# Three-layer graph network on one core: in the edge sums of phase B, where TensorE loads its register offsets

**Profile.** How to read it: one execution, slowest core, us unless ns; L and a number is a source line. 1 busy time by engine, 2 the same in 40 slices (tenths; PEclk the granted TensorE clock), 3 DMA queues, 4 the chain that set the end, 5 groups by cost and what they waited for, 6 DMA issues and landing times.

```text
span 9283.4 us, 202668 instructions
## 1 busy us (share of the span) xinstructions
PE 5733.2 (62%) x43629; PEld 5184.2 (56%) x43630; DVE 6889.0 (74%) x29195; ACT 3519.9 (38%) x8507; POOL 6080.2 (65%) x6294
## 2 busy tenths in 40 slices
PE   3135555555558886555555557887555555556886
PEld 1135555555558885555555557886555555556886
DVE  8877777777768887777777777887777777777888
ACT  0023223222237773222232225775232222324775
POOL 0017777777766656777777776665777777776664
PEclk7565555555559996555555558998555555556998
DMA  1014444444455554444444446554444444445554
GB/s 23 0 55 127 124 125 125 126 124 125 124 137 173 172 165 130 124 126 125 126 123 124 126 125 167 172 172 141 125 126 125 123 124 125 126 125 148 173 173 134
DMA packets 1077460, 1190.46 MB, mean 128 GB/s; under 512 B 643604, under 2 KB 647732, under 8 KB 1077428
## 3 DMA queue, kind: packets, MB, share of 16 engines
q1 hardware_dynamic: 877748, 821.70, 29.2%
q0 software_dynamic: 199680, 368.45, 16.9%
HBM read 827.22 MB, written 362.34 MB: 128 GB/s over the span
## 4 chain that ended last, share of the span: by engine, by line
POOL 43%; issue 24%; PE 18%; DVE 10%; ACT 2%; DVEq 2%; DMA 1%; ACTq 0%; POOLq 0%; SPq 0%
POOL got L524 22%; POOL k_hot L524 11%; POOL g_hot L524 10%; PE bank L550 10%; PE bank L683 3%; DVE acc L944 2%; DVE acc L945 2%; DVE p_all L1116 2%; PE bank L651 1%; ACT k_x L816 1%; DVE acc L1131 1%; PE bank L688 1%; PE bank L608 1%; PE bank L599 1%; PE bank L574 1%
## 5 line engine op out<-in xcount | busy, mean ns | idle before, releaser
L651 PE MATMUL bank<-p_all,onehot_t 128*128 x10032 | 2301.4, 424 | 1758.5 <-issue 1743.7
L651 PEld LDWEIGHTS bank<-p_all,onehot_t 128*128 128x128 f32 x10032 | 2186.6, 330 | 1809.5 <-issue 1809.5
L524 POOL DMA_INDIRECT got<-qx_table,index x2496 | 2368.2, 949 | 784.9 <-issue 781.5
L537 POOL DMA_INDIRECT got<-y_table,index x1248 | 1323.9, 1061 | 844.9 <-issue 431.6
L796 ACT ACTIVATE small<-small 128x8 f32<-128x8 f32 x624 | 130.2, 209 | 3788.7 <-DVE small L1078 3779.4
L524 POOL DMA_INDIRECT k_hot<-qx_table,index x1248 | 1177.7, 944 | 394.2 <-issue 377.8
L524 POOL DMA_INDIRECT g_hot<-qx_table,index x1248 | 1181.2, 946 | 380.3 <-issue 379.4
L550 PE MATMUL bank<-mask,onehots 128*128 128x3 bf16 x4992 | 669.5, 184 | 964.9 <-DVE mask L1089 964.6
L1116 DVE SCALAR_TENSOR_TENSOR p_all<-iota_b,col_hi,bank 128x104 f32<-128x104 bf16 x3768 | 953.4, 316 | 363.7 <-PE bank L683 358.6
L550 PEld LDWEIGHTS bank<-mask,onehots 128*128 128x128 bf16 x4992 | 516.4, 104 | 1228.5 <-issue 1124.0
L1054 DVE TENSOR_SCALAR onehots<-iota_b,rows_b 128x128 bf16<-128x128 bf16 x5016 | 905.6, 287 | 36.4
(11 more groups left out here) (168 smaller groups left out, 8966.5 us busy)
## 6 DMA issues: line engine op xcount, KB each, us to landing
onehot_t<-look_hot SPq DMA_DIRECT2D x474, 256.0 KB
k_x<-col_rows SPq DMA_DIRECT2D x318, 256.0 KB, 3.4
row_hot<-onehots SPq DMA_DIRECT2D x312, 256.0 KB
kept_x<-got SPq DMA_DIRECT2D x312, 256.0 KB, 3.1
look_hot<-k_x SPq DMA_DIRECT2D x312, 256.0 KB, 2.1
k_x<-kept_x SPq DMA_DIRECT2D x312, 256.0 KB
look_new<-row_hot SPq DMA_DIRECT2D x159, 256.0 KB
look_new<-col_rows SPq DMA_DIRECT2D x156, 256.0 KB
```

Source lines behind the costliest of these rows:

```text
L524: pool.indirect_dma_start(got[j][:, k, :], None, qx_table, bass.IndirectOffsetOnAxis(ap=index[j][:, k:k + 1], axis=0)).then_inc(a_got[j], 16)
L537: pool.indirect_dma_start(got[j][:, k, 0:HID], None, y_table, bass.IndirectOffsetOnAxis(ap=index[j][:, k:k + 1], axis=0)).then_inc(g_got[j ...
L651: last = mm(bank_p[h][:, k, :], onehot_t[h][:, k, :], p_all[:, ds(ids[k], 1), :].rearrange("p o d -> p (o d)"), start=True, stop=True)
```

**Old kernel.**

| what | value |
|---|---|
| time, median of 3 | 9294.84 us (9285.13 to 9298.75) |
| profiled execution, its own time | 9285.18 us |
| profiled execution, span | 9283.4 us |
| busy share of the span: PE, DVE, ACT, POOL | 62%, 74%, 38%, 65% |
| stretch 2900 to 3500 us (mostly phase B of the first layer), busy: PE, DVE, ACT, POOL | 531.56, 480.00, 428.02, 355.84 us of 600 |
| granted TensorE clock in that stretch | 0.99 |

**Task.**

```python
# x: 12500 x 64 float32; 200000 edges (row = src, col = dst)
for l in range(3):
    f1 = relu(x[row] @ nb_W[l] + nb_b[l])
    f2 = relu(x[col] @ self_W[l] + self_b[l])
    h = relu(concatenate([f1, f2], axis=1) @ att1_W[l] + att1_b[l])
    log_alpha = (h @ att2_W[l] + att2_b[l])[:, 0]
    mask = clip(sigmoid(log_alpha) * (ZETA - GAMMA) + GAMMA, 0.0, 1.0)
    rowsum = segment_sum(mask, row, num_segments=n) + 1e-06
    d_inv_sqrt = clip(rowsum ** (-0.5), 0.0, 10.0)
    vals = mask * d_inv_sqrt[row] * d_inv_sqrt[col]
    x = segment_sum(vals[:, None] * x[col], row, num_segments=n)     # phase B
    out = out + x
return layernorm(x_in + out)
```

**Modification.** TensorE gets a second set of 8 registers. `sum_edges` now reads the offsets of the sum that comes next right after it has cleared its bank, ahead of its waits for data, into the set that it doesn't use itself; nothing is loaded behind its products. The sums into banks 0 and 3 use set 0, those into banks 1 and 2 set 1. Products, waits and semaphores stay as they are.

```diff
-            spot = [pe.alloc_register(f"pe_spot{k}") for k in range(U)]
+            spot = [[pe.alloc_register(f"pe_spot{h}_{k}") for k in range(U)] for h in range(2)]
...
-                def load_spots(g):
-                    pe.load(spot, spot_of[0:1, ds(g * U, U)])
-
-                def sum_edges(to, hot, rows, there, ready, half, after):
+                def load_spots(h, g):
+                    pe.load(spot[h], spot_of[0:1, ds(g * U, U)])
+
+                def sum_edges(to, hot, rows, there, ready, half, h, after):
 
                     clear(to)
+
+                    load_spots(1 - h, after)
                     pe.wait_ge(*there)
                     for k in range(U):
-                        at = pe.snap(spot[k], min_val=0, max_val=U - 1)
+                        at = pe.snap(spot[h][k], min_val=0, max_val=U - 1)
                         if k % (U // 2) == 0:
                             pe.wait_ge(ready, half + (k // (U // 2) + 1))
                         last = plus(to[:, ds(at * HID, HID)], hot[:, k, :], rows[:, k, 0:HID])
-
-                    load_spots(after)
                     return last
...
-                load_spots(0)
+                load_spots(0, 0)
...
                         sum_edges(bank[i], k_hot[i], k_x[i], there, k_xs, (l * K_STEPS + k) * 2,
-                                  b * 4 + (1, 3, 4)[i]).then_inc(k_o[i], 1)
+                                  (0, 1, 1)[i], b * 4 + (1, 3, 4)[i]).then_inc(k_o[i], 1)
                         pick_rows(b, i + 2)
                         if i == 1:
                             pe.wait_ge(g_acc, m)
-                            sum_edges(bank[3], g_hot, g_x, (g_w, m + 1), g_xs, m * 2, b * 4 + 2).then_inc(g_o, 1)
+                            sum_edges(bank[3], g_hot, g_x, (g_w, m + 1), g_xs, m * 2, 0, b * 4 + 2).then_inc(g_o, 1)
```

**Estimate beforehand.** TensorE was taken to set the pace in phase B. Closing bank 1's gap gains 59 us and the load ahead of bank 3 costs 34 us: 25 us less, 9270 us, range 9234 to 9300 us.

**After the run.** Change in run time: -0.39%.

The changed kernel takes 9256.63 us (median of 8, 9253.75 to 9260.94), the kernel before 9293.58 us (median of 8): a ratio of 0.9961, 95% interval 0.995 to 0.9972. That is 37 us less. The profiled execution has a span of 9246.3 us, for 9283.4 us before, also 37 us less; so the two traces can be compared line by line. In them each float32 product stands as two MATMULs, so the 8 products of a sum are `x16`.

What follows compares the result with a forecast made beforehand.

Steps and rivals of the forecast that it cites:

- The gap behind bank 0: TensorE idle 0.40 us ahead of the pick after the sum into bank 0; closing it only lengthens bank 1's wait, worth nothing.
- The gap behind bank 1: TensorE idle 0.38 us ahead of the pick after the sum into bank 1; counts in full, 156 x 0.38 = 59 us.
- What is given back: Cost of the moved loads: 0.22 us bare ahead of bank 3, 34 us in all; other banks mostly waits or covered.
- the load ahead of bank 2: Moved load before the sum into bank 2; claimed covered by long float32 products and the clearing.
- the load ahead of bank 3: Moved load after 24 short products and one clearing; leaves TensorE without work 0.1 to 0.4 us, taken as 0.22 us.
- The sum: Whole kernel: 59 us gained minus 34 us given back, 25 us less, 9270 us.
- The 34.3 us of waits: Waits of the sum into bank 1 for ScalarE, spread as 34.3 / 44, some 0.8 us a round on the mean.

**Why the prediction was right in its path and short in its sizes.**

**Main cause.** On TensorE a load of eight registers holds the instruction stream for 0.59 us. Behind the sum into bank 1 that delayed the next pick, and this place lies on the cycle that sets the length of a round: sum into bank 1, pick, sums into banks 3 and 2, last pick, VectorE's look-up, ScalarE's scaling, the next sum into bank 1. The change takes 0.54 us off at this place and puts 0.42 us back ahead of banks 3 and 2: 0.12 us a round, 19 us in 156 rounds. The other 18 us are 12 rounds of about 15.0 us in which TensorE's clock fell, and which no longer occur. With this load alone moved the kernel takes 56 us less than before; with the other three moved and this one not, 61 us more. The changed kernel's median is 9256.63 us for 9293.58. So the main cause of the shorter round is this one load; the loads ahead of banks 3 and 2 work against it.

**The gap behind bank 0 is worth nothing.** The prediction said that a pick that starts earlier behind bank 0 only lengthens the wait for ScalarE ahead of bank 1. Right: with only that load moved, the gap closed and the time stayed (ratio 0.9999, 0.9989 to 1.0008).

**The gap behind bank 1 counts in full.** The prediction said that this one lies on the path to the next round's rows and counts in full. Right, but its size was too small: the prediction took the 0.38 us that the timeline shows as idle, and the place was worth 0.54 us. In the trace after, where the pick follows without a gap, it starts 0.16 us before the end that the profile models for the sum (3122.90 + 2.06 - 3124.80), its first weight load at 3124.69 still earlier. A gap read as idle time leaves this overlap out; start to start (2.44 us against 1.90) has it.

**What is given back.** The prediction put 0.22 us ahead of bank 3 and took the load ahead of bank 2 to be covered. Measured is 0.42 us in all. The sum into bank 3 starts 0.14 us later behind its pick, and the clearing that follows it comes 1.83 us after its start where before it came after 1.73: 0.24 us for the load ahead of bank 3, near the 0.22. The sum into bank 2 starts 0.30 us behind its clearing for 0.22 before, and the last pick 1.83 us behind that sum for 1.73: 0.18 us for the load ahead of bank 2, put at nothing. The split between the two is read from the trace; no run moves one without the other. So the step that failed is that long float32 products ahead of bank 2 cover the load. In the trace after, that load starts at 3127.4, while the sum into bank 3 still runs, and with its 0.59 us ends at about 3128.0, just as the clearing starts (3128.09). So the instructions of the sum into bank 2 reach the engine late: its weight loads start after 0.25 us of idle time, where before they followed with none. The load and the weight loads after, then the weight loads before:

```profile
L691 PEldq TENSOR_LOAD <-spot_of x1: 592/592/592, 3127.4 to 3127.4; - x1
3128.38 1.86 PEld L550 LDWEIGHTS bank<-p_all,onehots 128*128 128x128 f32 x16 [0.25 <-issue]
```
```profile
3135.43 1.97 PEld L550 LDWEIGHTS bank<-p_all,onehots 128*128 128x128 f32 x16
```

**The sum.** 0.38 - 0.22 = 0.16 us a round was forecast, 0.54 - 0.42 = 0.12 measured: 25 us for 19. That these two are near each other is luck, for the gain was put 0.16 us too low and the cost 0.20 us. That the time fell by 37 us and not by 19 is due to what the prediction leaves out. (The 34.3 us of waits that it spreads over 44 rounds are 44 waits in 42 rounds of phase B; the sum does not use them.)

**TensorE's clock.** The page before showed a granted clock of 0.99 in phase B, not 1.00, and the prediction passed over it. Behind that 0.01 were falls to the lower level: 24 products in 2.26 us instead of 1.27, at a granted clock of 0.50 (1.2 GHz), and a round longer by 1.5 us. Before one of them, the engine had waited 0.79 us, run one sum of 2.06 us and stood still 0.37 us behind it. The kernels that keep this pair of idle times around the sum into bank 1 (before, the load of bank 0 alone moved, all but bank 1's moved, the doubled clearing) have 12, 12, 16 and 12 such rounds among the rounds 3 to 48 of the three layers; the changed kernel has none. With bank 1's load alone moved there are three, and five falls of the clock: three begin behind the sum into bank 0, which there has such a pair around it (0.36 to 0.44 us idle, 2.06 us of products, 0.40 us idle), and two more come one round later, behind a wait of 1.14 and 1.18 us. The rule in the Trainium skill that bears on it (page "TensorE: Matmul & The Clock Gate", section "A second HAM failure mode: psum-queue depth-cycling") says that an engine idling briefly again and again between groups of products can swing between the two levels; this trace agrees, with waits of TensorE of at most 1.2 us in that stretch. That less idle time as a sum would do was my own theory, and it fell: with bank 1 cleared twice, which gives TensorE 0.21 us more to do in its wait, 48.5 us of idle time in a stretch went with the slow rounds, and the changed kernel has 50.4 us there and none. That it is the nearness of two idle times fits most of the falls in the six kernels but was not tested apart from the load; the cause of the falls stays open.

**What limits the round with bank 1's load alone moved.** It is 13.20 us where the terms give 12.97. The load behind the sum into bank 2, which cost nothing before, is bare there: that sum now starts 0.52 us before ScalarE has scaled the last of its rows, and the last pick starts a steady 0.14 us behind the end of the load (145 of 156 rounds). This is read from the trace; no run takes that load away.

**What to carry to other kernels.**

Moving a blocking instruction is priced place by place: find the cycle that sets the round, and move only the loads whose delay lies on it. Here one of the four moved loads brought the whole gain of the regular round, one was free and two cost; moving the one alone gave 56 us instead of 37. Then look again for what sets the round: with the one place shortened, a load that had been covered was bare. Take the worth of a gap from start to start against a place where the same groups follow each other closely, not from the idle column, and where the granted clock of a stretch is just below 1.00, look for single rounds that are longer than the rest.

**What the runs showed of the hardware.**

- A register load on TensorE (`TENSOR_LOAD`, eight registers) takes 0.59 us: 587 ns at least, 592 in the median of 627. The Trainium skill (page "DMA: Bandwidth & Descriptors", section "Latency and other measured facts") gives a floor of about 600 ns for it, and the trace agrees. How much of it shows depends on the work that TensorE still has when it starts. Before, behind bank 1 it started at 3131.5, 0.5 us ahead of the end of the products (3132.00), and 0.38 us was idle; behind bank 2 it started at 3136.4, 1.1 us ahead of their end (3137.54), and nothing was.
- Where such a load holds a pick, the pick's first weight load follows its end after 0.30 us (behind banks 0 and 1 before, in 149 and 150 of 156 rounds) or 0.14 us (behind bank 2, with bank 1's load alone moved).
- TensorE's clock fell for some 3 us, at nearly the same place of a round (2.0 to 2.4 us behind the first product into bank 1, before), every 9 to 11 rounds of 13.5 us, with TensorE busy 558 of 630 us; with all loads but bank 1's moved it fell every 8 or 9 rounds of 13.93 us. Keeping it busy 0.21 us longer a round with products of zeros did not change the number of falls: busy 570.5 of 630 us it had them, and the changed kernel, busy 569.9, had none.
